# A four-block transformer kernel: two self-attentions redone with head pairs in TensorE's row halves, and constant rows filled by transfer

## What was changed

Both self-attentions get the cross-attention's scheme: head pairs (e = 0 or 1) in the array's row halves, three stacked parts in place of four (the product of low by low parts is dropped), and maxima over a pair of PSUM banks at once. The projections and values run first, then the maxima of batches 0 and 1 and two units of batch 2, then 32 steps with one unit of maxima beside each of the first 14. Maxima are turned and sent for each batch. One stack load of a half follows all four jobs of that half. The exponential comes in two of 512 columns a step. The memsets of the keys' stacks (cross-attention and self-attentions) and of the queries' stack (self-attentions) give way to transfers from a row of ones in DRAM; the small memsets of the cross-attention's query stacks and of the values' ones stay.

```diff
@@ -46,7 +46,6 @@
 JOBS = NBLK + 2
 NUE = 8
 SENTINEL = -5.0
-TWO_ONES = float(np.array([1.0, 1.0], dtype=np.float16).view(np.float32)[0])
...
@@ -538,31 +538,35 @@
             def __init__(self, name, each):
                 self.s, self.each = sem("self_" + name), each
 
-        SELF_LOADS = 16
+        SELF_LOADS = 12
 
 
         SELF_JOBS = [(half, n, m) for half in range(2) for n in range(2) for m in range(KT)]
-        SELF_ITEMS = B * H // 2
-        ITEMS_AFTER = {5: range(0, 10), 6: range(10, 21), 7: range(21, SELF_ITEMS)}
-        def items_beside(n):
-            return range(SELF_ITEMS + min(3 * n, SELF_ITEMS), SELF_ITEMS + min(3 * n + 3, SELF_ITEMS))
-        SELF_MAX_STEP = -(-SELF_ITEMS // 3)
+        PAIRS_B = H // 2
+        SELF_UNITS = 2 * (H // GH)
+        SELF_EARLY = 2
+        SELF_STEPS = 2 * NG
+        SELF_TURN_STEP = {7: 2, 15: 3}
+        def unit_beside(n):
+            i = SELF_EARLY + n
+            return divmod(i, SELF_UNITS) if i < 2 * SELF_UNITS else None
+        SELF_RING = B * SELF_UNITS + B + NG
+        SELF_ROWS = 3 * 16
 
         signals = {
             "fproj": Counted("qk_product", 8), "fhi": Counted("high_parts", 0),
             "flo": Counted("low_parts", 8),
-            "fst": Counted("parts_stored", 128), "qk0_loaded": Counted("first_stacks_loaded", 16 * SELF_LOADS),
+            "fst": Counted("parts_stored", 256), "qk0_loaded": Counted("first_stacks_loaded", 16 * SELF_LOADS),
             "qk1_loaded": Counted("second_stacks_loaded", 16 * SELF_LOADS),
-            "rows_set": Counted("constant_rows_set", 3), "vproj": Counted("v_product", T),
-            "vtaken": Counted("v_copied", T), "s1": Counted("scores_first_pass", B * H),
-            "mx": Counted("maxima", B * H), "mT": Counted("maxima_transposed", 2),
-            "mp": Counted("maxima_parts", 2), "mrow": Counted("maxima_rows_stored", 96),
-            "s2": Counted("scores_second_pass", 2 * NG), "exp": Counted("weights", 2 * NG),
-            "pv": Counted("weighted_values", 2 * NG), "oc": Counted("weighted_values_copied", NG),
-            "oT": Counted("weighted_values_transposed", NG), "on": Counted("group_normalised", NG),
+            "rows_set": Counted("constant_rows_set", 1 + 2 * 16), "vproj": Counted("v_product", T),
+            "vtaken": Counted("v_copied", T), "ring": Counted("ring_pairs_written", SELF_RING),
+            "mx": Counted("ring_pairs_read", SELF_RING),
+            "mp": Counted("maxima_parts", B), "mrow": Counted("maxima_rows_stored", B * SELF_ROWS),
+            "s2": Counted("head_pair_scores", 2 * SELF_STEPS), "exp": Counted("head_pair_weights", 2 * SELF_STEPS),
+            "pv": Counted("weighted_values", SELF_STEPS), "oc": Counted("weighted_values_copied", NG),
         }
 
         class SelfAttention:
@@ -571,10 +575,10 @@
             def __init__(self, turn, scope):
                 i = f"self{turn}_"
                 self.turn = turn
-                self.hi = sb(i + "hi", [P, KT, NTOK], F16, scope)
-                self.lo = sb(i + "lo", [P, KT, NTOK], F16, scope)
-                self.k = sb(i + "k", [P, B * H, S], F16, scope)
-                self.q = sb(i + "q", [P, B * H, S], F16, scope)
+                self.hi = sb(i + "hi", [P, 2, KT, NTOK], F16, scope)
+                self.lo = sb(i + "lo", [P, 2, KT, NTOK], F16, scope)
+                self.k = sb(i + "k", [P, B * PAIRS_B, S], F16, scope)
+                self.q = sb(i + "q", [P, B * PAIRS_B, S], F16, scope)
                 self.v = sb(i + "v", [P, T, H, HV], F32, scope)
 
             def wait(self, eng, what, n):
...
@@ -847,7 +852,14 @@
                         dst = qs[g % NBK][at:at + 3, :, :].rearrange("i p (t b n) -> i (p t) b n", t=2, n=32)[:, :, b, :]
                         sp.dma_start(dst, prt_rows[32 * b + 12 * e:32 * b + 12 * e + 12, :]).then_inc(s_mrow, 16)
 
-            sp.wait_ge(s_init4, 1)
+            def one_rows(i):
+                for e in range(2):
+                    at = HALF * e + X_MAX
+                    sp.dma_start(kst[i][at:at + 3, :, :],
+                                 ones_scr.rearrange("o (p n) -> o p n", p=2).to_broadcast([3, 2, S2])).then_inc(s_q[i], 16)
+            sp.wait_ge(s_x, 3 * T)
+            sp.wait_ge(s_xz, 32)
             load_keys(0, 0)
             load_keys(0, 1)
             for k in range(KT):
...
             sp.wait_ge(s_qst, 16 * 8)
-            sp.wait_ge(s_init4, 2 * NBK)
+            sp.wait_ge(s_init4, NBK)
             load_queries(0)
+            one_rows(0)
             load_queries(1)
+            one_rows(1)
             load_keys(1, 0)
             load_values(0)
             load_keys(1, 1)
             load_keys(2, 0)
             load_keys(2, 1)
             load_queries(2)
+            one_rows(2)
+            one_rows(3)
             sp.wait_ge(s_mxt, 1)
             max_rows(0)
 
@@ -885,35 +901,47 @@
 
 
             def self_io(sa, scr):
-                def max_rows(half):
-                    sa.wait(sp, "rows_set", 3)
-                    sa.wait(sp, "mp", half + 1)
+                def max_rows(b):
+                    sa.wait(sp, "mp", b + 1)
+                    if b:
+                        sa.wait(sp, "mrow", SELF_ROWS * b)
                     for i in range(3):
-                        sp.dma_start(sa.q[R_MAX + i:R_MAX + i + 1, 32 * half:32 * half + 32, :], m_prt[0:64, i, :])\
-                            .then_inc(signals["mrow"].s, 16)
+                        at = R_MAX + i
+                        sp.dma_start(sa.q[at:at + HALF + 1:HALF, PAIRS_B * b:PAIRS_B * (b + 1), :],
+                                     m_prt[32 * b:32 * b + 32, i, :]).then_inc(signals["mrow"].s, 16)
+                for e in range(2):
+                    at = HALF * e + R_MAX
+                    sp.dma_start(sa.k[at:at + 3, :, :],
+                                 ones_scr.rearrange("o (h n) -> o h n", n=S).to_broadcast([3, B * PAIRS_B, S]))\
+                        .then_inc(signals["rows_set"].s, 16)
                 for half in range(2):
+                    bs = slice(2 * half, 2 * half + 2)
+                    for i in range(4):
+                        n, m = divmod(i, KT)
+                        sa.wait(sp, "flo", 4 * half + i + 1)
+                        for part, src in enumerate((sa.hi, sa.lo)):
+                            sp.dma_start(scr[n, part, bs, m * P:(m + 1) * P, :].rearrange("b p q -> p b q"),
+                                         src[:, half, m, n * 512:(n + 1) * 512].rearrange("p (b q) -> p b q", b=2))\
+                                .then_inc(signals["fst"].s, 16)
+                    sa.wait(sp, "fst", 128 * (half + 1))
                     for n in range(2):
-                        sa.wait(sp, "flo", 4 * half + 2 * n + 2)
-                        for part, src in enumerate((sa.hi, sa.lo)):
-                            sp.dma_start(scr[n, part].rearrange("(k p) q -> p k q", p=P)[:, :, half * 512:(half + 1) * 512],
-                                         src[:, :, n * 512:(n + 1) * 512]).then_inc(signals["fst"].s, 16)
-                        sa.wait(sp, "fst", 64 * half + 32 * (n + 1))
-                        order, dst = (((0, 1, 0, 1), sa.q), ((0, 0, 1, 1), sa.k))[n]
+                        order, dst = (((0, 1, 0), sa.q), ((0, 0, 1), sa.k))[n]
                         for r, part in enumerate(order):
-                            for b in (2 * half, 2 * half + 1):
-                                sp.dma_start(dst[16 * r:16 * r + 16, b * H:(b + 1) * H, :],
-                                             scr[n, part].rearrange("(h d) (b q) -> b d h q", d=HD, b=B)[b])\
+                            for e in range(2):
+                                src = scr[n, part, bs].rearrange("b (h e d) q -> e d (b h) q", e=2, d=HD)[e]
+                                at = HALF * e + HD * r
+                                sp.dma_start(dst[at:at + HD, 2 * PAIRS_B * half:2 * PAIRS_B * (half + 1), :], src)\
                                     .then_inc(signals[f"qk{half}_loaded"].s, 16)
-                max_rows(0)
-                max_rows(1)
+                for b in range(B):
+                    max_rows(b)
 
 
             sp.wait_ge(s_x, 4 * T)
             sp.dma_start(cosT[:, :], a["cosT"]).then_inc(s_small, 16)
             sp.dma_start(sinT[:, :], a["sinT"]).then_inc(s_small, 16)
             self_io(sa5, self_scr[0])
-            sa5.wait(sp, "on", NG)
+            sa5.wait(sp, "mx", SELF_RING)
             sp.dma_start(r_w1[:, :, :], a["r_w1"].rearrange("(k p) n -> p k n", p=P)).then_inc(s_wa, 16)
             sp.dma_start(r_w2[:, :, :], a["r_w2"].rearrange("(k p) n -> p k n", p=P)).then_inc(s_wa, 16)
             sp.wait_ge(s_x, 5 * T)
...
@@ -1241,7 +1269,7 @@
 
                 p, qt, kb = product_of(i)
                 if i == 0:
-                    pe.wait_ge(s_q[g % NBK], 96 * (g // NBK + 1))
+                    pe.wait_ge(s_q[g % NBK], 32 + 96 * (g // NBK + 1))
```

(235 more changed lines are left out.)

26 lines of the change are left out of this document (6 added, 20 removed).

## What the kernel has to compute

```python
# self-attention (numpy form); the first rotates q and k by position, the second doesn't
q, k, v = split_heads(xn @ Wq + bq), split_heads(xn @ Wk + bk), split_heads(xn @ Wv + bv)
s = einsum("bhqd,bhkd->bhqk", q, k) / sqrt(16)        # b 4, h 16, q and k 256
p = exp(s - s.max(-1)) ; p = p / p.sum(-1)
o = merge_heads(einsum("bhqk,bhkd->bhqd", p, v)) @ Wo + bo
```

## Baseline

| what | us |
|---|---|
| median of 3 runs | 2139.26 |
| profiled execution | 2140.07 |
| its span | 2138.3 |
| PE busy | 1760.7 (82%) |
| DVE busy | 1362.5 (64%) |
| ACT busy | 1062.9 (50%) |
| POOL busy | 328.7 (15%) |
| granted TensorE clock, mean | 0.905 |
| first self-attention, projections to first product of the first pass (1632 to 1673) | 41 |
| last steps of the same, without maxima beside them (1749 to 1780) | 31 |

### Profiler output for the unedited kernel

The page is one execution under the profiler, slowest core; times in us unless marked ns, Lnnn a source line. Parts: engine busy times, 40 slices in busy tenths (PEclk is TensorE's granted clock), DMA queues, the critical chain, the costliest instruction groups (busy, mean ns, idle before and its releaser), DMA issues.

```text
span 2138.3 us, 35084 instructions
## 1 busy us (share of the span) xinstructions
PE 1760.7 (82%) x14036; PEld 971.8 (45%) x14036; DVE 1362.5 (64%) x2183; ACT 1062.9 (50%) x1834; POOL 328.7 (15%) x255
## 2 busy tenths in 40 slices
PE   7999857878869999937999999999995588757876
PEld 5566644545547888611333333333342244523442
DVE  2312253263066999869999999999826654236556
ACT  3312111666653777313999999999970044112510
POOL 3213121676603000230000000000002000200000
PEclk9989979999978999966999999999997698968968
DMA  7123010777635566255253443533002611063100
GB/s 292 42 77 133 1 37 17 217 229 233 213 100 178 179 217 217 70 103 87 55 89 73 79 84 65 97 55 76 23 1 35 79 12 40 20 83 36 41 0 20
DMA packets 134879, 198.14 MB, mean 93 GB/s; under 512 B 20886, under 2 KB 100136, under 8 KB 130476
## 3 DMA queue, kind: packets, MB, share of 16 engines
q1 hardware_dynamic: 133052, 191.56, 35.5%
q0 software_dynamic: 1664, 4.33, 0.6%
HBM read 144.55 MB, written 50.99 MB: 91 GB/s over the span
## 4 chain that ended last, share of the span: by engine, by line
DVE 40%; PE 38%; SPq 8%; DMA 5%; issue 4%; ACT 2%; POOL 2%; DVEq 0%; ACTq 0%; POOLq 0%
DVE mx_part L2088 25%; SPq L741 5%; PE bank L1130 3%; PE pair L1471 3%; PE pair L1163 2%; DVE mx L2178 2%; DVE w_lo L1909 2%; PE bank L986 2%; PE bank L1266 2%; DMA xT<-x_slots 2%; PE bank L248 2%; PE bank L1375 2%; PE bank L1030 1%; PE pair L1325 1%; PE bank L306 1%
## 5 line engine op out<-in xcount | busy, mean ns | idle before, releaser
L1640 ACT ACTIVATE pexp_all<-bank 128x512 f32<-128x512 f32 x1024 | 551.9, 595 | 94.4 <-PE bank L1280 80.9
L2088 DVE TENSOR_REDUCE mx_part<-pair 128x2 f32<-128x1024 f32 x512 | 583.1, 1218 | 13.0 <-PE pair L1252 10.7
L1266 PE MATMUL bank<-pexp_all,vst 128*17 128x256 f32 x4096 | 321.7, 386 | 5.9 <-issue 5.9
L1252 PE MATMUL pair<-kst,qs 49*128 49x512 f16 x1024 | 210.0, 407 | 40.8 <-DVE mx_part L2088 28.0
L1280 PE MATMUL bank<-qs,kst 52*128 52x256 f16 x2048 | 203.3, 271 | 0.0
L1252 PEld LDWEIGHTS pair<-kst,qs 49*128 49x128 f16 x1024 | 50.4, 93 | 269.6 <-DVE mx_part L2088 215.1
L1280 PEld LDWEIGHTS bank<-qs,kst 52*128 52x128 f16 x2048 | 120.7, 95 | 56.9 <-ACT pexp_all L1640 18.4
L1650 ACT ACTIVATE pexp_all<-pair 128x1024 f32<-128x1024 f32 x64 | 65.5, 1024 | 151.7 <-PE pair L1395 150.2
L1266 PEld LDWEIGHTS bank<-pexp_all,vst 128*17 128x17 f32 x4096 | 68.6, 95 | 114.7 <-issue 105.0
L2178 DVE TENSOR_REDUCE mx<-bank 128x2 f32<-128x512 f32 x128 | 81.4, 685 | 32.6 <-PE bank L1347 30.3
L1163 PE MATMUL pair<-w_hi,hid_hi 128*128 128x256 f16 x368 | 100.3, 273 | 2.1 <-DVE w_lo L1909 2.1
(11 more groups left out here) (311 smaller groups left out, 3314.2 us busy)
## 6 DMA issues: line engine op xcount, KB each, us to landing
w_f<-in_w_all SPq DMA_DIRECT2D x34, 1024.0 KB, 6.2
kst<-k_scr SPq DMA_DIRECT2D x192, 128.0 KB
v_scr<-v_st SPq DMA_DIRECT2D x64, 272.0 KB, 2.6
vst<-v_scr SPq DMA_DIRECT2D x16, 1088.0 KB, 5.6
ctx_sb<-in_ctx SPq DMA_DIRECT2D x16, 1024.0 KB, 4.9
cT<-in_ctxT SPq DMA_DIRECT2D x32, 512.0 KB, 4.4
k_scr<-k_hi SPq DMA_DIRECT2D x128, 64.0 KB, 2.6
k_scr<-k_lo SPq DMA_DIRECT2D x128, 64.0 KB, 2.3
```

Source lines behind the costliest of these rows:

```text
L1252: last = pe.matmul(pair[n % 2][:, e * 512:(e + 1) * 512], qs[g % NBK][rws, p, qt * P:(qt + 1) * P], kst[g % NBK][rws, p, kb * 512:(kb + 1) ...
L1266: last = pe.matmul(bank[3][32 * h:32 * h + HV, 0:S], vst[g % 2][:, c, h * HV:(h + 1) * HV], unit_exp[n % NUE][:, p * S:(p + 1) * S], start ...
L1640: act.activation(unit_exp[n % NUE], bank[SCORE_BANKS[n % 3]], ACT.Exp, scale=SCALE).then_inc(s_exp, 1)
L2088: dve.tensor_reduce(mx_part[:, :, 2 * p + qt, kb], pair[n % 2][:, :].rearrange("p (e k) -> p e k", e=2), X_AXIS, ALU.max).then_inc(s_mx, 1)
```

## Measured

Run time went down by 4.4%.

The kernel after takes 2045.34 us (median of 8 runs, 2038.82 to 2051.28) against 2139.07 us before: a ratio of 0.9559, 95% interval 0.9541 to 0.9576, 94 us less. Its profiled execution took 2046.58 us with a span of 2044.8 us. The forecast was 2060 us.

A forecast was written before the change was run, and what follows sets the result against it. It took VectorE held up beside GpSimd's memsets and each self-attention's first pass and steps as the bounds. Gains of 31 + 28 + 20 = 79 us gave 2060 us, range 2036 to 2086 us.

The forecast's parts named there:

- The memsets: Self-attentions and ahead of the cross-attention: VectorE no longer held up beside GpSimd's large memsets, 31 us gained, nearly all on the chain.
- The term of the second self-attention: Second self-attention: same new order as in the first, but its projections were cheaper, so a gain near 20 us.
- the first term: First self-attention: steps begin some 21 us sooner and take 52 us for 61, a gain near 28 us.
- The steps: Each self-attention: fourteen steps with one maximum take 29 us, the other 18, bound by TensorE, 23 us; 52 for 61.
- The way to the other side: Self-attentions: stacks 25 us later per stage, half clock stretching steps 20 us each; about 2150 us; chance of slower 0.02.

## Review

### Why the prediction was right

The forecast was 2060 us from three terms: 31 us for VectorE no longer held up by memsets, 28 us in the first and 20 us in the second self-attention. Measured were 2045.34 us against 2139.07 us before and, in the trace, about 29, 34 and 32 us.

**The main cause** of the gain is that VectorE takes the maxima ahead of the steps without a break. In the kernel before, the stretch from the first maximum to the first exponential took 46.0 us in the first self-attention and 38.3 us in the second; it now takes 21.9 us in both, 40 of the 94 us. The maxima themselves cost about the same, 32 of 685 ns or 18 of 1216 ns, some 22 us. The other 24 us of the first self-attention are two things in the chain of waits of the kernel before:

```profile
1680.11 4.71 PE pair L1325 x8
...
1688.17 1.21 DVE mx L2178 x2
...
1694.81 4.19 PE pair L1325 x8
...
1702.35 0.61 DVE mx L2178
...
1713.16 6.04 DMA self_q<-m_prt
1719.33 0.60 PE pair L1395 x4
```

First, the last two projections stood between the maxima, and VectorE took no maximum for 7.25 and 6.73 us (3.37 and 3.35 us in the second self-attention, whose projections are cheaper). Now all eight projections run while the first stacks are on their way, and the wait for the stacks did not grow (41.5 us for 41.6). Second, from the last maximum to the first exponential it took 10.0 us (10.8 in the second), in which the maxima were turned and sent. Now batch 0's are sent while the next maxima are taken, which break off for 1.2 us only, and the first exponential starts 0.14 us behind the last maximum.

With the last two projections and half the values put back between the maxima, the stretches were 45.2 and 39.3 us and the kernel took 2085.17 us, 35 us more by its ratio to the kernel before (0.9723 for 0.9559). That shows that a projection between the maxima lies open. It is no measure of this part's share of the 94 us: some 7 us of each stretch were a wait for the second half's stacks, which the kernel before did not have, because its steps began without the second half. How much the hidden sending of the maxima is worth was read from the trace and not isolated by a run.

**The memsets**, GpSimd's fills of the constant rows, are the second cause, sized about right. With them written again to unused tiles the kernel took 2075.92 us, 31 us more by its ratio (0.9704), while the self-attentions stayed as they were. The kernel before shows how: GpSimd's memset of 6.92 us began at 1604.31, and a TENSOR_SCALAR of 128x8, which alone takes 0.17 us, began at 1605.32 and ended with it. The timeline of the kernel before:

```profile
1603.79 0.75 DVE L217 BATCH_NORM_STATS2 stats<-x 128x6 f32<-128x256 f32 x2
...
1604.31 6.92 POOL L2434 MEMSET self_k<- 64x8192 f32 x1
1604.64 0.64 DVE L225 BATCH_NORM_AGGREGATE meanvar<-stats 128x2 f32<-128x6 f32 x8
1605.32 5.94 DVE L227 TENSOR_SCALAR var_eps<-meanvar 128x8 f32<-128x8 f32 x1
```

The eight aggregations inside the same memset take their usual 0.64 us; only the TENSOR_SCALAR waits. The Trainium skill, page "SBUF — State Buffer", section "Who interferes with whom", says that a tensor_scalar in a two-port mode takes the port pair which VectorE shares with GpSimd, and that whoever comes second is blocked for the whole instruction. This trace agrees, with 5.94 us against 0.17; it does not show the mode of the instruction.

**The term of the second self-attention was too small**, 20 us forecast against 32. The working of the first term (25 us from the first maximum to the steps, and 9 us less in the steps) would give 22 us for it. The stretch took 21.9 and not 25 us, because no turning was left open behind the maxima; the same 3 us were missed in the first. And the stacks, taken to come no sooner, came 6.4 us sooner (30.1 us of waiting for 36.5). With one head at full height and four parts instead of three the wait was 34.4 us, so most of that goes with the fourth part and its bytes.

**The steps**, 32 in each self-attention, were forecast at 52 us and took 49.6 and 50.6, against 59.6 and 59.7 before. The reason given was sound (steps with a maximum beside them bound by VectorE, the others by TensorE), but the 14 with a maximum took 1.7 us each (1680.4 to 1704.3 us, 23.9 us) and not 2.1, and the 18 others 1.4 us (25.7 us with the last group's turning) and not 1.25; the two errors partly offset each other. What makes the steps shorter than before is not that two products run side by side: unpaired products over all 128 rows, in the new order, took 50.5 and 51.4 us. The exponentials in two halves, one wide maximum in place of three narrow ones, and 14 steps in place of 11 with maxima are what is left; they weren't separated.

**What the prediction did not see** is what the row halves do. The change puts the two heads of a pair into the array's two row halves, 51 rows each, and the forecast has no term for that. With the same 51-row stacks and both heads in the same half, so that no two products run side by side, the kernel took 2123.77 us, and 77 of the 94 us were gone, 71 of them in the steps (85.7 us each for 49.6 and 50.6). The granted clock was 0.50 of 2.4 GHz throughout, though TensorE was busy 36.00 us of 36.00 in a stretch of them; over all 128 rows it was 1.00 (busy 47.19 of 50), and with two products side by side 0.91. So pairing buys no speed over full rows in this stage. It makes it possible to use short stacks, with three parts, fewer bytes and no filling, without paying for them in clock. The same shows in the kernel before: given its constants by transfer, with products over 64 and 67 rows, it became slower (2163.37 us, ratio 1.0107), with its steps at 0.64 of the full clock for 0.94 and some 20 us longer in each self-attention. That the forecast of the steps held is in this respect luck: it had no reason why short products would keep the clock.

**The way to the other side** that the prediction named was stacks arriving 25 us later in each self-attention and TensorE at half clock after an idle first pass. The stacks did not arrive later. The clock did fall to 0.58 in the first pass, but rose again while the steps ran (0.83 in their first 25 us, then 1.00).

**The rest**: with the turning of the first two batches put back behind all their maxima, the kernel took 2051.59 us (ratio 0.9592). These 7 us are not clear of the intervals; the trace places 4 in the self-attentions. Short stacks in pairs, against one head in all 128 rows with its memsets, are worth 46 us (2091.11 us, ratio 0.9772), of which some 23 are the memsets again. These differences carry 7 to 10 us to either side, overlap, and don't add up to the 94. By the trace alone the parts are 40.5 us for the maxima without a break, 29.5 for the memsets, 19 for the steps and 6.5 for stacks that come sooner; that is 2 us more than the spans differ by. The wide maxima were not tried alone; by their times (32 of 1216 ns for 64 of 685) they are 5 us a stage at most.

### What to carry to other kernels

When a projected tile goes out to memory and returns in another layout, finish every producer of the later part before consuming the first: a producer put in between costs its own time, and what needs the later part then waits for its store and load (35 us here, for two projections and half the values between the maxima of each self-attention). Keep GpSimd's large fills away from VectorE's small operations, or let a transfer do them; two fills of 7 us that nothing waits for cost some 11 us here in each self-attention. And look at the granted clock before shortening a contraction: products over 51 rows in place of 128 saved no time in the steps, and ran at half the clock unless a second product ran beside them.

### What the runs showed of the hardware

In the steps of one and the same stage the granted clock went with how many of the array's rows the f16 products of queries and keys covered, and not with how busy TensorE was. It was 0.94 and 1.00 with 128 rows, 0.91 with two products of 51 rows side by side, 0.64 with products of 64 and 67 rows, and 0.50 with 51 rows alone, where TensorE was busiest (84.92 of 86 us, for 47.19 of 50 over 128 rows). These are means of a stretch between the levels of 1.2 and 2.4 GHz; in the second self-attention they are 0.94, 0.97, 0.90, 0.61 and 0.50. Four products over 256 columns took 0.61 us with 128 rows and 1.03 us with 51. The work that weights the values was the same in all of them.

The Trainium skill, page "TensorE: Matmul & The Clock Gate", Part 1 on the clock gate, ties the clock to how busy TensorE has recently been. By that rule the 51-row steps would run at the full clock, and take about the 50.5 us of the full rows. The trace differs, with 0.50 while TensorE was busy 36.00 us of 36.00 and 85.7 us for the steps, and the measurement decides.
